# A graph-network kernel: weights applied per visit in the second convolution, projections in seven unequal groups, edge puts in passes' tails

## The chip, the cores and the metric

The kernel runs on one NeuronCore of a Trainium2 chip. The metric is the device time of one execution in microseconds (us), as the median of three runs. The core's engines work from queues of their own: TensorE (PE) multiplies, VectorE (DVE) and ScalarE (ACT) do elementwise work, GpSimd (POOL) issues the indirect DMAs, that is gathers and scatters by a list of row numbers, and SyncE (SP) issues plain DMAs. They wait for each other on semaphores.

## The reference

x has 3125 rows of 256. Four residual layers follow each other, each on the normalized x (`ln` subtracts the row's mean and divides by its standard deviation):

```python
def graph_conv(h, W):                      # 50000 edges, sorted by dst
    return segment_sum((h @ W)[src] * edge_weight[:, None], dst, 3125)

x = x + graph_conv(graph_conv(ln(x), W1), W2)
x = x + top1_moe(ln(x))                    # 8 experts of 489 places, 256 -> 1024 -> 256
h = relu(layernorm(gat(ln(x), 4 heads)))   # attention over the same edges
x = x + gat(h, 1 head)
z = ln(x)                                  # a gate by attention over 32768 other, unsorted edges
g = top2_softmax(mean_of_heads(layernorm(gat(z @ W_gat))))
x = x + sum(g[e] * (gelu(z @ W1[e] + b1[e]) @ W2[e] + b2[e]) for e in 4 experts)
```

A convolution is linear, so the two weights can be put into one product W1 W2, applied at any one place: before, between or behind the two sums over edges.

## The kernel before

Rows lie in 25 tiles (T) of 128. x stays in SBUF as `X`, a second array `ACC` takes sums, `XN` is a third of that size. The phases follow each other, with a barrier of all engines between two (class `Phase`):

- `c0`, the first convolution (`convolve`), on normalized x without weights; beside it `Opening` loads and sorts out everything, `CountEdges` counts the gate's 32768 edges by destination tile, and W1 W2 is put into `W["c1"]`.
- `p1` (`project`, kind "acc"): `ACC` times `W["c1"]`, tile by tile, stored to DRAM as `support[1]`. VectorE has no part in that; it runs `running_sums` there (L908 to L916), one scan over 25 x 256 columns and two passes: the running number of each of the gate's edges in its class.
- `c1`, the second convolution, gathers from `support[1]` and adds into `X`. Ahead of its visits VectorE runs `PlaceEdges` (L950 to L977), which makes the place of each edge from those numbers, and `LaterNeeds` (L770 to L815), which clears `XN`, from which ScalarE's queue stores zeros to DRAM (L796), and waits for them.
- `rt` routes rows to experts, `ex` runs the eight experts, `p2` (first="combine") gathers their rows, adds them to x, normalizes and multiplies for the first attention; `t2` (`attend`) is that attention; `p3` (first="attention") normalizes its result and multiplies; `t3` is the second attention; `gatep` (first="both") adds, normalizes and multiplies for the gate; the last phase does the gate and the four experts.

A convolution is 56 blocks of 7 gathers of 128 rows each, one per GpSimd instruction (`gather_rows`, L488), in seven buffers (DEPTH): block b waits until block b - 7 was used. SyncE (`follow`, L455 to L480) tells TensorE which blocks have landed and GpSimd which buffers are free. A visit is one block for one tile of destinations; a block that spans two tiles has two. There are 80 visits, in pairs, their tiles and blocks read from a table by each engine (`visit_turn`). In a visit VectorE makes seven selection matrices (L1042, L1045), TensorE sums by them (seven products in f32, which the trace shows as 14 instructions, L1089), and VectorE adds the sum from PSUM into the destination (L1052).

`project` takes tiles in five groups (TURNS) of five (U). For a group VectorE does the work ahead of it (`before`, L250 to L270), the moments (L276 to L282) and, after ScalarE's root of the variance (L342), the normalized tiles (L288 to L297). ScalarE works from one list: `root(i + 1)` stands ahead of the first tile of group i, then per tile the copy of the transposed tile (L363) and, three tiles behind, of the result (L368 to L373). TensorE transposes (L407) and multiplies (L415) tile by tile. SyncE stores the first four groups as wholes (L231) and the last five tiles singly (L237).

`put_edges` (L986) scatters the 32768 gate edges to their places, 128 for each of 256 puts. They are shared out by `PUTS`: 16 in rt, 186 in ex, 16 in p2 behind its gathers, 38 in p3 between its groups.

## Time and profile before

| | us |
|---|---|
| median of three runs (3003.48 to 3008.38) | 3003.88 |
| the profiled execution | 3004.68 |
| its span | 3002.9 |
| c0 | 0 to 537.8 |
| p1 | 538.97 to 568.6 |
| c1 | 569.7 to 1069.6 |
| rt | 1070.6 to 1129 |
| ex | 1131 to 1375 |
| p2 | 1376.3 to 1434 |
| t2 | 1435 to 1948.1 |
| p3 | 1949.1 to 2007 |
| t3 | 2008 to 2515.4 |
| gatep | 2516.5 to 2557.5 |
| last | 2558.5 to 3003 |

Over the span TensorE is busy 2088.5 us (70%), GpSimd 2085.2 (69%), VectorE 1662.8 (55%) and ScalarE 574.1 (19%). These are means over phases with different limits: the 40 slices of the page show GpSimd at 7 tenths through both convolutions and both attentions, TensorE at 9 in the last phase. The mean granted clock of TensorE is 0.859 of full speed. A gather's busy time in the profile is followed by a gap that counts as idle, "issue"; a queue of gathers that waits for nothing so reads as 7 tenths.

### The profile page before, as it was taken

How to read it: one execution, taken by the hardware profiler on the slowest of the kernel's cores; microseconds unless marked ns; L12 is line 12 of the kernel's file. 1: busy time of each engine (PE TensorE's matmuls, PEld its weight loads, DVE VectorE, ACT ScalarE, POOL GpSimd, SP SyncE). 2: the span in 40 equal slices, each digit the busy share in tenths (PEclk: the TensorE clock that was granted, in tenths of full speed). 3: DMA queues.
4: the chain of work that ended last, by engine and by line, in shares of the span. 5: the costliest groups of instructions: out<-in, count | busy, mean ns of one | idle time of the engine just before them, and what ended most of it. 6: DMA issues, size and time to landing. Idle time of an engine off the chain costs nothing. (4 is left out here: it accounts for less than half of the span.)

```text
span 3002.9 us, 43756 instructions
## 1 busy us (share of the span) xinstructions
PE 2088.5 (70%) x9295; PEld 1617.9 (54%) x9296; DVE 1662.8 (55%) x5814; ACT 574.1 (19%) x2000; POOL 2085.2 (69%) x2166
## 2 busy tenths in 40 slices
PE   3766666476666668995567777646676766999983
PEld 1555544454455555664355555535555555777762
DVE  6554434754344343225666666676566566566668
ACT  2000000200000031222455555540000003322210
POOL 5777777377777767777677777577777772677770
PEclk9988888788888858997788888878888897999996
DMA  5333333443333332324444544334454443222113
GB/s 165 104 105 104 105 105 105 136 124 105 105 105 104 104 129 69 118 91 78 137 132 130 132 130 132 94 83 132 130 132 130 132 130 109 68 61 62 35 23 113
DMA packets 175240, 321.77 MB, mean 107 GB/s; under 512 B 47748, under 2 KB 116930, under 8 KB 174762
## 3 DMA queue, kind: packets, MB, share of 16 engines
q0 software_dynamic: 94816, 217.12, 27.9%
q1 hardware_dynamic: 75684, 95.53, 10.1%
q10 hardware_dynamic: 4646, 8.09, 0.9%
q8 instruction: 31, 0.51, 0.1%
q14 instruction: 63, 0.52, 0.1%
HBM read 286.59 MB, written 34.00 MB: 107 GB/s over the span
## 5 line engine op out<-in xcount | busy, mean ns | idle before, releaser
L488 POOL DMA_INDIRECT c_G<-support,src_t x784 | 752.7, 960 | 306.2 <-issue 238.3
L488 POOL DMA_INDIRECT t_G<-atable,src_t x784 | 753.0, 961 | 249.6 <-issue 238.3
L1089 PE MATMUL ps<-c_G,c_S 128*128 x2240 | 614.9, 439 | 345.3 <-SPq L472 236.6
L1089 PEld LDWEIGHTS ps<-c_G,c_S 128*128 128x128 f32 x2240 | 489.2, 223 | 470.8 <-issue 388.4
L2074 POOL DMA_INDIRECT la_G<-gtable,last_lst x280 | 273.4, 976 | 149.4 <-issue 85.0
L1405 PE MATMUL ps<-t_G,t_S 128*128 x1120 | 315.2, 441 | 73.2 <-DVE t_S L1326 73.2
L1405 PE MATMUL ps<-t_M,t_S 128*128 128x260 f32 x1120 | 329.8, 457 | 39.2 <-DVE t_M L1348 28.5
L1045 DVE TENSOR_SCALAR c_S<-iota,c_dw 128x128 f32 x1120 | 306.3, 365 | 42.8 <-DVE c_dw L1042 42.8
L986 POOL DMA_INDIRECT fsorted<-rec,put x256 | 253.9, 992 | 83.0 <-issue 80.0
L1405 PEld LDWEIGHTS ps<-t_G,t_S 128*128 128x128 f32 x1120 | 241.8, 222 | 119.2 <-issue 78.2
L1405 PEld LDWEIGHTS ps<-t_M,t_S 128*128 128x128 f32 x1120 | 250.7, 230 | 90.6 <-issue 43.3
L1253 ACT ACTIVATE t_M<-t_G,t_wt 128x64 f32 x960 | 237.7, 334 | 0.0
L1391 PE MATMUL ps<-EDB,t_ST 128*128 x1148 | 54.0, 171 | 219.7 <-DVE t_ST L1276 118.7
L2394 PE MATMUL ps<-last_w,ACC 128*128 128x256 f32 x800 | 192.4, 394 | 5.2 <-DVE la_ys L2220 4.7
L1391 PEld LDWEIGHTS ps<-EDB,t_ST 128*128 128x128 bf16 x1148 | 45.6, 97 | 268.3 <-issue 258.7
L2347 PE MATMUL ps<-XN,last_w 128*128 128x320 f32 (+1 forms) x640 | 183.1, 440 | 0.1
L2394 PEld LDWEIGHTS ps<-last_w,ACC 128*128 128x128 f32 x800 | 149.0, 194 | 26.2 <-issue 7.1
L1326 DVE TENSOR_SCALAR t_S<-iota,t_dw,t_wt 128x128 f32<-128x128 f32 x560 | 151.0, 355 | 0.0
L2347 PEld LDWEIGHTS ps<-XN,last_w 128*128 128x128 f32 x640 | 117.1, 192 | 42.6 <-ACT ACC L2100 4.3
L2100 ACT ACTIVATE ACC<-ps,la_b 128x320 f32<-128x320 f32 (+1 forms) x160 | 83.4, 521 | 281.3 <-PE ps L2347 281.3
L1052 DVE TENSOR_TENSOR X<-X,ps 128x256 f32 x80 | 33.4, 418 | 180.2 <-PE ps L1089 180.2
L1052 DVE TENSOR_TENSOR ACC<-ACC,ps 128x256 f32 x80 | 33.4, 418 | 163.2 <-PE ps L1089 163.1
(382 smaller groups left out, 2440.8 us busy)
## 6 DMA issues: line engine op xcount, KB each, us to landing
t_rows<-drows SPq DMA_DIRECT2D x112, 224.0 KB, 3.4
ew<-in_L_ffn_w_dram SPq DMA_DIRECT2D x16, 1024.0 KB
c_G<-support,src_t POOLq DMA_INDIRECT x784, 2.8
t_G<-atable,src_t POOLq DMA_INDIRECT x784
la_rows<-frows SPq DMA_DIRECT2D x20, 448.0 KB, 3.7
support<-ACC SPq DMA_DIRECT2D x9, 640.0 KB, 3.8
ymix<-la_ys SPq DMA_DIRECT2D x8, 640.0 KB, 3.7
la_G<-gtable,last_lst POOLq DMA_INDIRECT x280
```

What stands on the lines that cost most here:

```text
L488: pool.indirect_dma_start(out=G[:, b % DEPTH, j, :], out_offset=None, in_=table[:, :], in_offset=bass.IndirectOffsetOnAxis(ap=m.src[:, b, ...
L986: pool.indirect_dma_start(out=m.fsorted[:, :], out_offset=bass.IndirectOffsetOnAxis(ap=m.put[:, c:c + 1], axis=0), in_=m.rec[:, c, :], in_ ...
L1045: ins = v.tensor_scalar(S[:, p, j, :], m.iota[:, ds(P * t, P)], dw[:, p, 0, j:j + 1], dw[:, p, 1, j:j + 1], ALU.is_equal, ALU.mult)
L1089: ins = pe.matmul(m.ps[:, p, 0:D], S[:, p, j, :], G[:, ds(b[p] % DEPTH, 1), j, :], start=(j == 0), stop=(j == B - 1))
L1253: ins = act.activation(M[:, p, j:j + 1, C * h:C * h + C], G[:, ds(q, 1), j, C * h:C * h + C], ACT.Copy, scale=wt[:, p, j, h:h + 1])
L1326: ins = v.tensor_scalar(S[:, p, j, :], m.iota[:, 0:P], dw[:, p, j:j + 1], wt[:, p, j, 0:1], ALU.is_equal, ALU.mult)
L1391: ins = pe.matmul(m.ps[:, 2 + p, j * 6 * H:(j + 1) * 6 * H], ST[:, p, j, :], m.EDB[:, ds(t, 1), 0:6 * H], start=True, stop=True)
L1405: ins = pe.matmul(m.ps[:, p, 0:W], S[:, p, j, :], row, start=(j == 0), stop=(j == B - 1))
L2074: pool.indirect_dma_start(out=G[:, q, j, :], out_offset=None, in_=m.gtable[:, :], in_offset=bass.IndirectOffsetOnAxis(ap=lst[:, c, 0:1].bi ...
L2100: act.activation(hid[:, n % 2, g_, hf * HW:hf * HW + cols], m.ps[:, 1 + k % 2, 0:cols], ACT.Gelu, bias=b1[:, FT * e + g_:FT * e + g_ + 1]) ...
L2347: ins = pe.matmul(m.ps[:, 1 + k_ % 2, 0:cols], w1[:, e, k, g_ * P:(g_ + 1) * P], m.XT[:, i, k, HW * hf:HW * hf + cols], start=(k == 0), st ...
L2394: ins = pe.matmul(m.ps[:, 3 + k, (j - j0) * D:(j - j0 + 1) * D], hid[:, n % 2, g_, j * P:(j + 1) * P], w2[:, e, g_, :], start=(g_ == 0), s ...
```

## The change

Four things change. First, p1 is gone. A new `convolve_weighted` stores the unweighted sums of `ACC` at once as `support[1]`, five DMAs on SyncE, gathers from that, and applies `W["c1"]` to each visit's sum: ScalarE copies it out of PSUM, TensorE transposes it in two halves, ScalarE copies that, TensorE multiplies, and VectorE adds the product into `X`, one pair of visits later than before; for that it reads the table of the pair before a second time (`first_of`). Second, the class sums go to VectorE's work at the start of c1, ahead of `PlaceEdges`, and become 25 scans of 256 that begin anew for each class, each with a pass of its own; ones and scan lie in PSUM. Third, projections take their tiles in seven groups of 2, 4, 5, 5, 4, 3 and 2; tiles from number 16 on (counted from zero) are stored singly. Fourth, the puts are shared out anew: 4 behind c1's gathers (where GpSimd first waits for the zeros and the places), 15 in rt, 184 in ex, 14 in p2, 9 behind t2's gathers, 24 in p3, 6 behind t3's.

```diff
-PUTS = (16, 202, 218)
+SIZES = (2, 4, 5, 5, 4, 3, 2)
+LATE = 4
+PUTS = (4, 19, 203, 217, 226, 250)
...
 def project(...):
+    cuts = list(itertools.accumulate((0,) + SIZES))
+    groups = list(zip(cuts, cuts[1:]))
+    late = groups[LATE][0]
+    turn_of = {t: i for i, (a, b) in enumerate(groups) for t in range(a, b)}
...
+                    for i, (a, b) in enumerate(groups):
                         if first == "attention":
                             sp.wait_ge(s_one, i + 1)
+                        for lo, hi in ((a, b),) if b <= late else ((t, t + 1) for t in range(a, b)):
+                            sp.wait_ge(s_out, hi)
+                            sp.dma_start(rows[:, lo:hi, :], m.ACC[:, lo:hi, 0:width]).then_inc(s_dma, 16)
...
-                if order is not None:
-                    running_sums(v, m, order, step)
...
                 for t in range(T):
+                    i = turn_of[t]
+                    if norm and i + 1 < len(groups):
+                        if t == groups[i][0]:
                             root(i + 1)
+                        due_now = groups[i][1] + -(-(t + 1 - groups[i][0]) * SIZES[i + 1] // SIZES[i])
+                        while on_act and scaled < due_now:
+                            scale(scaled)
+                            scaled += 1
                     turn(t)
...
 class LaterNeeds:
     def gpsimd(self, pool, m):
-        pass
+        pool.wait_ge(self.s_zero, 4 * 16)
...
 class CountEdges:
-        step(v.tensor_tensor_scan(tot[:], m.ones[:, 0:T], cnt[:], -1.0, ALU.mult, ALU.add))
-        step(v.tensor_scalar(tot[:], tot[:], 2.0, None, ALU.add))
+        step(v.tensor_scalar(tot[:], cnt[:], 1.0, None, ALU.add))
...
-def running_sums(v, m, o, step):
-    step(v.tensor_tensor_scan(run, m.ones[:, 0:1].broadcast_to([P, T * ECOL]), hot.rearrange("p t c -> p (t c)"), 0.0, ALU.mult, ALU.add))
-    step(v.tensor_tensor(run3, run3, spread(off[:], wide), ALU.add))
-    step(v.tensor_tensor(run3, run3, hot, ALU.mult))
+class RunningSums:
+    def vector(self, v, m):
+        one = m.ps[:, 6, 0:ECOL]
+        run = m.ps[:, 7, 0:ECOL]
+        step(v.memset(one, 1.0))
+        for t in range(T):
+            step(v.tensor_tensor_scan(run, one, hot[:, t, :], 0.0, ALU.mult, ALU.add))
+            step(v.scalar_tensor_tensor(out=out[:, t, :], in0=run, scalar=off[:, t:t + 1], in1=hot[:, t, :], op0=ALU.add, op1=ALU.mult))
...
 class PlaceEdges:
     def gpsimd(self, pool, m):
-        pass
+        pool.wait_ge(self.s_placed, 1)
...
+def convolve_weighted(nc, m, name, table, w, extra, into):
+            def _(sp):
+                for i in range(TURNS):
+                    sp.dma_start(table.rearrange("(t p) c -> p t c", p=P)[:, U * i:U * i + U, :],
+                                 m.ACC[:, U * i:U * i + U, 0:D]).then_inc(s_tab, 16)
+                sp.wait_ge(s_tab, 16 * TURNS)
+                follow(sp, m, s_rows, s_ready, s_mm, 1, s_free)
+            def _(pool):
+                pool.wait_ge(s_tab, 16 * TURNS)
+                gather_rows(pool, m, G, table, s_rows, s_free)
+                for x in beside:
+                    x.gpsimd(pool, m)
+                put_edges(pool, m, 0, PUTS[0], s_eput)
+                pool.wait_ge(s_eput, 16 * PUTS[0])
+            def _(act):
+                for x in beside:
+                    x.load(act, m)
+                def out_of_bank(n, p):
+                    act.wait_ge(s_mm, n + 2)
+                    act.copy(sums[:, p, :], m.ps[:, p, 0:D]).then_inc(s_sums, 1)
+                def turn(n, p):
+                    act.wait_ge(s_tr, n + 1)
+                    act.copy(turned[:, p, :, :], m.ps[:, 2 + p, 0:2 * P].rearrange("p (k n) -> p k n", k=2)).then_inc(s_turned, 1)
...
+            def _(v):
+                for x in beside:
+                    x.vector(v, m)
...
+                with v.Fori(1, turns) as i:
+                    t, b = visit_turn(nc, v, m, i)
+                    place(2 * i, 0, t[1], b[0])
+                    add(2 * i - 2, 0, first_of(i - 1))
+                    place(2 * i + 1, 1, t[2], b[1])
+                    add(2 * i - 1, 1, t[0])
...
+            def _(pe):
+                def turn(n, p):
+                    pe.wait_ge(s_sums, n + 1)
+                    for k in range(2):
+                        ins = pe.transpose(m.ps[:, 2 + p, k * P:(k + 1) * P], sums[:, p, k * P:(k + 1) * P], m.ident[:])
+                def weigh(n, p):
+                    pe.wait_ge(s_turned, n + 1)
+                    pe.wait_ge(s_add, n + 1)
+                    for k in range(2):
+                        ins = pe.matmul(m.ps[:, 4 + p, 0:D], turned[:, p, k, :], w[:, k, :], start=(k == 0), stop=(k == 1))
+                with pe.Fori(1, turns) as i:
+                    t, b = visit_turn(nc, pe, m, i)
+                    sum_up(2 * i, 0, b[0])
+                    weigh(2 * i - 1, 1)
+                    turn(2 * i, 0)
+                    sum_up(2 * i + 1, 1, b[1])
+                    weigh(2 * i, 0)
+                    turn(2 * i + 1, 1)
...
 def attend(...):
             def _(pool):
                 gather_rows(pool, m, G, table, s_rows, s_free)
+                put_edges(pool, m, puts[0], puts[1], s_eput)
+                pool.wait_ge(s_eput, 16 * (puts[1] - puts[0]))
...
-                project(nc, m, "p1", "acc", m.W["c1"], D, table=m.support[1], order=order)
-                convolve(nc, m, "c1", m.support[1], lambda f, S: (PlaceEdges(f, order), LaterNeeds(f, A)), m.XX)
+                convolve_weighted(nc, m, "c1", m.support[1], m.W["c1"], lambda f: (RunningSums(f, order), PlaceEdges(f, order), LaterNeeds(f, A)), m.XX)
...
-            project(nc, m, "gatep", "ln", m.W["gat"], 20, heads=4, first="both", gat=1, on_act=U,
+            project(nc, m, "gatep", "ln", m.W["gat"], 20, heads=4, first="both", gat=1, on_act=True,
```

## Rows read from the trace of the kernel before

**Rows 1.** The page's costliest group: busy us, mean ns | idle before, releaser.

```profile
L488 POOL DMA_INDIRECT c_G<-support,src_t x784 | 752.7, 960 | 306.2 <-issue 238.3
```

**Rows 2.** Timeline, GpSimd in c1: start us, us, operation [idle before <-releaser].

```profile
570.29 0.94 POOL L488 DMA_INDIRECT c_G<-support,src_t  x1 [41.32 <-POOLq L85]
...
1061.83 0.95 POOL L488 DMA_INDIRECT c_G<-support,src_t  x1 [0.30 <-issue]
```

**Rows 3.** Timeline of VectorE from the end of c0 to c1's first placing.

```profile
538.98 13.49 DVE L914 TENSOR_TENSOR_SCAN XN<-ones,order_room 128x6400 f32<-128x6400 f32 x1 [1.16 <-PEq L85]
...
569.70 10.84 DVE L969 TENSOR_REDUCE order_pos<-XN 128x256 f32<-128x6400 f32 x1 [3.51 <-PEq L85]
```

**Rows 4.** Windows: stretch; PE, PEld, DVE, ACT, POOL busy; clock, DMA, GB/s.

```profile
558.00:559.00 1.00, 1.00 (x7) 0.87 (x6) 1.00 (x1) 0.56 (x3) 0.00 (x0) 1.00 0.96 339
607.00:608.00 1.00, 1.00 (x4) 0.82 (x3) 0.90 (x5) 0.00 (x0) 0.70 (x2) 0.50 0.47 123
660.00:760.00 100.00, 61.40 (x230) 48.79 (x231) 42.00 (x151) 0.00 (x0) 75.78 (x80) 0.87 0.36 105
2530.00:2558.00 28.00, 27.29 (x140) 27.16 (x138) 13.42 (x59) 20.06 (x93) 0.00 (x0) 0.50 0.13 42
```

**Rows 5.** Line 231's DMA issues: ns min/median/max, first to last start; then landing us.

```profile
L231 SPq DMA_DIRECT2D support<-ACC x4: 360/364/395, 546.2 to 562.5; - x4
...
DMA to landing us min/median/max: 3.6/3.9/7.3
```

**Rows 6.** Timeline of VectorE in routing: a short scan.

```profile
1092.79 0.34 DVE L1639 TENSOR_TENSOR_SCAN rt_run<-rt_mask,rt_oh 128x88 f32<-128x88 f32 x1
```

**Rows 7.** Timeline of c1's first stretch: zero stores, first sums, first add.

```profile
590.56 0.84 ACTq L796 DMA_DIRECT2D slots<-XN  x2
...
605.81 9.09 PE L1089 MATMUL ps<-c_G,c_S 128*128 x28 [39.26 <-DVE c_S L1045]
...
612.05 0.42 DVE L1052 TENSOR_TENSOR X<-X,ps 128x256 f32 x1 [4.14 <-PE ps L1089]
```

**Rows 8.** Timeline of p1: transposes of two tiles in sequence, and a copy out.

```profile
560.33 0.38 PE L407 MATMUL ps<-ident,ACC 128*128 128x128 f32 x2
...
561.41 0.38 PE L407 MATMUL ps<-ident,ACC 128*128 128x128 f32 x2
...
561.83 0.37 ACT L363 COPY p_xt<-ps 128x256 f32<-128x256 f32 x1 [0.44 <-PE ps L407]
```

**Rows 9.** Timeline of c1's early visits: two pairs of sums, VectorE's table reading.

```profile
626.92 6.31 PE L1089 MATMUL ps<-c_G,c_S 128*128 x28 [1.84 <-DVE c_S L1045]
...
635.03 6.30 PE L1089 MATMUL ps<-c_G,c_S 128*128 x28 [1.80 <-DVE c_S L1045]
...
648.90 0.17 DVE L1042 COPY c_dw<-dw_t 128x14 f32 x1 [1.74 <-issue]
```

**Rows 10.** Timeline of c1's end: the last sums but one, the last add.

```profile
1056.14 9.20 PE L1089 MATMUL ps<-c_G,c_S 128*128 x28 [4.72 <-SPq L472]
...
1069.22 0.42 DVE L1052 TENSOR_TENSOR X<-X,ps 128x256 f32 x1 [3.29 <-PE ps L1089]
```

**Rows 11.** Timeline of GpSimd: first work of p3 and of the last phase.

```profile
1953.65 0.11 POOL L324 MEMSET ACC<- 128x5 f32 x1 [21.34 <-DVEq L260]
...
2567.89 0.95 POOL L2074 DMA_INDIRECT la_G<-gtable,last_lst  x1 [64.40 <-DMA gtable<-iota]
```

**Rows 12.** Timeline of ScalarE's roots in p2, p3 (two of them) and gatep.

```profile
1414.12 0.21 ACT L342 ACTIVATE rstd<-rstd 128x5 f32<-128x5 f32 x1 [3.61 <-DVE rstd L281]
...
1980.87 0.21 ACT L342 ACTIVATE rstd<-rstd 128x5 f32<-128x5 f32 x1 [2.55 <-DVE mean L282]
...
1989.10 0.21 ACT L342 ACTIVATE rstd<-rstd 128x5 f32<-128x5 f32 x1 [2.56 <-DVE mean L282]
...
2527.15 0.21 ACT L342 ACTIVATE rstd<-rstd 128x5 f32<-128x5 f32 x1 [2.35 <-DVE rstd L281]
```

**Rows 13.** Timeline of GpSimd in c0, beside VectorE's building of the visit table.

```profile
57.23 2.26 POOL L488 DMA_INDIRECT c_G<-support,src_t  x1 [0.30 <-issue]
```

More of the change, by code:

```diff
@@ L147, in alloc_edges, with project @@
         m.W[k] = sb(f"W_{k}", [P, 2, n])
-def project(nc, m, name, kind, w, cols, heads=0, table=None, first=None, gat=0, bias=None, scales=(), puts=None, on_act=0, order=None, fetch=None):
+def project(nc, m, name, kind, w, cols, heads=0, table=None, first=None, gat=0, bias=None, scales=(), puts=None, on_act=False, fetch=None):
     full = cols + heads
+    cuts = list(itertools.accumulate((0,) + SIZES))
+    groups = list(zip(cuts, cuts[1:]))
+    late = groups[LATE][0]
+    turn_of = {t: i for i, (a, b) in enumerate(groups) for t in range(a, b)}
     width = cols + 1 if heads == 1 else cols
@@ L180, in project @@
         s_gc = f.sem("gc")
-        s_g = [f.sem(f"g{k}") for k in range(TURNS)] if first == "combine" else None
+        s_g = [f.sem(f"g{k}") for k in range(len(groups))] if first == "combine" else None
         s_par = f.sem("par")
@@ L226, in _ @@
                 if table is not None:
-                    for i in range(TURNS - 1):
-                        sp.wait_ge(s_out, U * (i + 1))
+                    rows = table.rearrange("(t p) c -> p t c", p=P)
+                    for i, (a, b) in enumerate(groups):
                         if first == "attention":
                             sp.wait_ge(s_one, i + 1)
-                        sp.dma_start(table.rearrange("(t p) c -> p t c", p=P)[:, U * i:U * i + U, :],
-                                     m.ACC[:, U * i:U * i + U, 0:width]).then_inc(s_dma, 16)
-                    if first == "attention":
-                        sp.wait_ge(s_one, TURNS)
-                    for t in range(T - U, T):
-                        sp.wait_ge(s_out, t + 1)
-                        sp.dma_start(table.rearrange("(t p) c -> p t c", p=P)[:, t, :], m.ACC[:, t, 0:width]).then_inc(s_dma, 16)
-                    sp.wait_ge(s_dma, 16 * (TURNS - 1 + U))
+                        for lo, hi in ((a, b),) if b <= late else ((t, t + 1) for t in range(a, b)):
+                            sp.wait_ge(s_out, hi)
+                            sp.dma_start(rows[:, lo:hi, :], m.ACC[:, lo:hi, 0:width]).then_inc(s_dma, 16)
+                    sp.wait_ge(s_dma, 16 * (sum(b <= late for a, b in groups) + T - late))
             @block.vector
@@ L290, in scaled @@
                     if on_act:
-                        v.scalar_tensor_tensor(out=nmr[:, U * i:U * i + U], in0=m.mean[:, U * i:U * i + U], scalar=-1.0, in1=r,
+                        v.scalar_tensor_tensor(out=nmr[:, lo:hi], in0=m.mean[:, lo:hi], scalar=-1.0, in1=r,
                                                op0=ALU.mult, op1=ALU.mult).then_inc(s_rc, 1)
-                    for j in range(on_act, U):
-                        t = U * i + j
-                        if i >= 2:
+                        return
+                    for t in range(lo, hi):
+                        if t >= 2 * U:
                             v.wait_ge(s_tr, t - 2 * U + 1)
@@ L304, in _ @@
                     moments(0)
-                    for i in range(TURNS):
-                        if i + 1 < TURNS:
+                    for i in range(len(groups)):
+                        if i + 1 < len(groups):
                             before(i + 1)
                         scaled(i)
-                        if i + 1 < TURNS:
+                        if i + 1 < len(groups):
                             moments(i + 1)
                 elif norm:
-                    for i in range(TURNS):
+                    for i in range(len(groups)):
                         before(i)
@@ L319, in _ @@
                 lo, hi = puts if puts is not None else (0, 0)
[L320 to L321 removed]
+                cut = [lo + (hi - lo) * k // T for k in cuts]
+                for i, (a, b) in enumerate(groups):
                     if first == "attention":
                         pool.wait_ge(s_div, i + 1)
[L324 removed]
+                        pool.memset(m.ACC[:, a:b, D:D + 1], 1.0).then_inc(s_one, 1)
                     if first == "combine":
[L326 removed]
+                        for t in range(a, b):
                             pool.indirect_dma_start(
@@ L976, in vector @@
         step(v.scalar_tensor_tensor(out=pos[:], in0=hif[:], scalar=float(FCH), in1=pos[:], op0=ALU.mult, op1=ALU.add))
-        step(v.tensor_copy(m.put[:], pos[:]))
+        v.tensor_copy(m.put[:], pos[:]).then_inc(self.s_placed, 1)
+        v.wait_ge(self.s_placed, 1)
     def tensor(self, pe, m):
@@ L1169, in vector, with attend @@
         step(ins)
-def attend(nc, m, name, H, table, late):
+def attend(nc, m, name, H, table, late, puts):
     one = H == 1
@@ L1203, in attend @@
         s_free = f.sem("free")
+        s_eput = f.sem("eput")
         s_col = f.sem("col")
```

190 lines of the change are left out of this document (136 added, 54 removed).

## The prediction, made before the changed kernel ran

> **What bounds the kernel now.** I read the page's groups by cost first: GpSimd's 784 gathers of the two convolutions are the costliest line [rows 1], and its idle time stands nearly all ahead of phases. Then GpSimd's own timeline in the second convolution (c1) [rows 2]: 392 gathers from 570.29 to 1061.83, one each 491.54/391 = 1.257 us (a row's 0.95 plus 0.30 of issue), with nothing missing between them. So c1 lasts as long as its gathers, and they begin after an idle time of 41.32 us. VectorE's timeline tells what lies in that idle time [rows 3]: the first convolution is over 1.16 us before 538.98, then comes p1, the multiplication of 25 tiles by W, whose stores the gathers read. Where GpSimd bounds a phase, other engines' work is free until it reaches GpSimd's pace; what counts is when gathers start, whether they are ever held up, and the tail behind the last one. The three other projections run tile by tile, and ScalarE's roots show which tiles' moments they wait for.
>
> **The change part by part.** All on the profiled run, 3004.68 us: 0.8 above the median of 3003.88, and 1.8 more than its own span of 3002.9, which no edit touches.
>
> *Start of c1's gathers.* p1 goes; the unweighted sums are stored at once. The stores are 25 x 128 x 256 x 4 B = 3.28 MB, beside 0.54 MB of small loads. While p1 stored, a stretch of 1 us moved 339 GB/s [rows 4]; 3.82 MB take 11.3 us. A store of 0.66 MB landed 3.9 us after issue [rows 5], of which 1.9 are its bytes at that rate, so 2.0 are fixed; issue takes 0.36. Gathers can start at 538.98 + 0.4 + 11.3 + 2.0 = 552.6 in place of 570.29: **-17.7 us** (at twice the fixed time -15.7; at the shortest landing, 3.6, -18).
>
> *What VectorE prepares.* The class sums were one scan over 6400 (13.49 us) and two passes beside p1's TensorE; now 25 scans of 256 and 25 passes run ahead of the placing. A scan of 88 took 0.34 [rows 6], one of 6400 13.49 [rows 3]: 2.08 ns an element and 0.16 fixed, so 0.69 for 256. A 128x256 pass with one operand in PSUM took 0.42 [rows 7]. With some 0.07 for two handshakes a step costs 1.18, all 25 29.5: 538.98 to 568.7 with the memset. Before, placing began at 569.70, so it is 1 us earlier. Bounds: at the scan's rate for the second pass too, or with 0.1 more of each of the 50, 5 to 7 us more; nothing excludes a gain of some 4 (handshakes hidden).
>
> *Does that hold up GpSimd?* It can: there are seven buffers of seven gathers, and the eighth block, at 552.6 + 49 x 1.257 = 614.2, needs the first sum. ScalarE must first see its zero stores landed: issued at 590.56 before [rows 7], a microsecond earlier now. They move 4.3 MB beside the gathers; at 607 the core still moved 123 GB/s, against 105 of gathers alone [rows 4]. I put their end at 608 and ScalarE free at 610. The first sum comes from VectorE's selection, at 604.8 by the row of 605.81 [rows 7], and takes about 6 of the two visits' 9.09 us, since the clock there is 0.50 [rows 4], 1.2 GHz: done at 611, needed at 614.2. The sum alone frees the buffer, so ScalarE doesn't delay it. **0**, with some 3 us of cover; behind that each us of lateness is a us of stall.
>
> *c1's visits.* Each gets two transposes, a copy out on both sides and two multiplications by W. p1 did just that per tile: its tiles followed at 561.41 - 560.33 = 1.08 us [rows 8], at clock 0.98 to 1. Two visits' sums take 6.31 [rows 9], a pair 6.31 + 2.16 = 8.5, with the turn of the loop 9.2 to 10.2. VectorE has a second reading of the visit table, bounded by the first, 1.74 [rows 9]; now it paces the catching up at 635.03 - 626.92 = 8.1 us a pair, so 9.0 to 9.9. GpSimd delivers a pair of visits (80 visits, 392 gathers) each 2 x 392/80 x 1.257 = 12.3. Hidden, **0**. The copies of ScalarE (0.37 [rows 8]) have 0.86 of multiplying between them. From 611, 40 pairs of 9.9 would end at 1007, so the lag of some 50 us is made up in c1; 11.0 a pair would be the limit.
>
> *c1's tail.* The last block but one was ready at 1056.14; from there two visits took 9.20, at low clock again, and the end was 1069.22 + 0.42 [rows 10]. Now it is ready at 1038.4. 9.2 for its visits, 2.2 for their products, up to 1 of loop, 3.3 for the last sum, then transposes 0.2, copy 0.5, product 1.1, add 0.5: 1056.4, with handshakes 1057.0, against 1069.64. So the tail grows by some 5 (4 to 10, if the products run at half clock) and c1 gains **-12.6** (-7 to -15). The four edge puts behind the gathers take 4 x 1.26 = 5 us and land near 1051, inside this tail; without that cover they'd cost 6.
>
> *Puts.* Their price is an indirect DMA's 1.26 (as a gather [rows 2]). The experts' 186 are the longest queue there, about level with the last stores: two fewer, **-0.7** (0 to -2.5). Routing has one fewer, behind a wait: 0. GpSimd stood idle 21.34 us before p3 [rows 11], to which nine puts in t2's tail add 11.3 and their landing of some 4 [rows 5]; before the last phase it stood idle from 2503.5 [rows 11], and t3 ended at 2515.4: six puts, 7.5 and 4. 0, and up to 3 each if they outlast the tail. The new waits stand last in GpSimd's queues; only the phase's end is behind them.
>
> *Groups of 2, 4, 5, 5, 4, 3, 2.* A root stands on ScalarE ahead of the first tile of the group before its own. In p2 the fourth root, at 1414.12 [rows 12], needs 20 tiles combined and has 15 tiles behind it. Now the root that needs 20 tiles (the fifth) has 14 behind it: one tile of about 1.1 (p1's cadence [rows 8]), and 0.5 for tile-wise stores later in step: **-1.6** (-3 to 0). In p3 VectorE bounds: 8.22 us from the fourth root to the fifth [rows 12]. The fifth, at 1989.10, has ten tiles behind it. Seven groups add two fixed shares of some 1.85 (an estimate: nine small passes of about 0.2, as the root's 0.21), and the last root then comes near 1994.2 with five tiles behind it: 5.1 later (two shares and the two handshakes to ScalarE), five tiles of 1.1 fewer, **-0.4** (-2 to +3, as VectorE has more to do). In gatep the first tiles go sooner, but the third root, which needs 11 tiles, stands ahead of the third tile at about 2529.5, where the second, for ten, stood at 2527.15 [rows 12], ahead of the first; behind it TensorE is full at clock 0.50 [rows 4], so the delay nets **+0.7** (-0.5 to +2.3). Single late stores: nothing but the last of them is waited for, 0.
>
> Sum: -12.6 - 0.7 - 1.6 - 0.4 + 0.7 = **-14.6**, 2990.1 for the profiled run, 2989.3 for the median; I say 2989.
>
> **The rivals.** *A late first sum.* The preparation takes longer by x, and GpSimd stalls for x - 3. With every one of the 50 steps at 0.8 it is 40 us, 11 more, and 8 of stall: 2997; at 16 more, all of c1's gain is gone, 3002. For it: the step's two prices come from other shapes, and the zero stores come later by the same amount. Against: both prices lie on one line with long and short rows. 0.13.
>
> *VectorE slows the gathers.* In the first convolution a gather beside VectorE's passes with two SBUF operands took 2.26 us in place of 0.95 [rows 13]. The class sums now lie beside the first 16 us of gathers, some 13; at the mean of the two, 1.6, and 0.30 of issue, only 8.5 go, so 5.6 us are lost (8 at 2.26 throughout): 2995. Against: each of the new steps has one operand in PSUM, and beside c1's adds, of that kind, gathers kept 75.78/80 = 0.95 [rows 4]. 0.08. The Trainium skill, "SBUF — State Buffer", section "Who interferes with whom", says that a VectorE instruction with two SBUF inputs contends with a GpSimd one that reads SBUF, and one with at most one doesn't; [rows 13] agrees with the first half, and by the second this rival falls away.
>
> *TensorE paces c1 (slower).* It decides in c1's visits: with round trips to ScalarE in each, TensorE is granted 0.50, as in gatep, where it held 0.50 though busy 27.3 of 28 us [rows 4], and as in c1's first pairs. A pair is then 9.1 [rows 7] + 2 x 2 + 0.7 = 13.8, over GpSimd's 12.3, and c1 ends at 611 + 40 x 13.8 = 1163. A mixed clock gives less: at 12.0 a pair c1 ends at 1091 and the whole at 3023. Slower than before begins at a pair of 11.7 (611 + 468 = 1079, 9.4 behind the old end, less 2.0 gained elsewhere). Against: from 660 to 760 the granted clock was 0.87 with 61% busy [rows 4], and more work is in it now. 0.09. Between 11.0 and 11.7 it eats the gain: 0.04, 2997.
>
> That the change doesn't do what it says is no case of its own: p1 and its 31 us ahead of the gathers are gone by the program.
>
> **How the numbers follow.** Forecast 0.66, its own range 2982 to 2995. Late sum 0.13 (2993 to 3003), slowed gathers 0.08 (2995), pair near its limit 0.04, slower 0.09. From 2981 to 3000 lie nine tenths of the forecast, all slowed gathers, and two thirds of the late sums: 0.8. A measurement of this kernel can tell about 0.2%, 6 us, from no change: faster means below 2997.9. That is the forecast, the slowed gathers and half of the late sums, 0.81; same 0.10, slower 0.09.
>
> **What would show it.** Right: c1's first gather near 552.6 after c0's end at 537.8; 392 gathers at 1.257 without a gap; a first sum before the eighth block is asked for; c1's last add near 1057; clock near 0.9. Wrong: an idle GpSimd near 614, gathers of over 1 us near 560, pairs over 11 us from 700 on, or an edge put that ends a phase.

## The result and the profile after

The changed kernel took 2988.47 us (2985.58 to 2990.41, four runs), the kernel before 3003.68 beside it: a ratio of 0.9946, 95% interval 0.9931 to 0.9961. The forecast was 2989, from -14.6 on the profiled run, and the profiled run of the changed kernel took 2990.20, 14.48 less than that of before. So sum and sign are right; whether the terms are is another question, and the phases answer it. That the two agree to 0.1 us is luck: the differences in the last column below add up to -11.0, and the medians of two sets of runs differ by 15.2 and 18.8 us. In the profiled runs, the lengths between first instructions of phases, with a second profile of each kernel from the experiments below:

| stretch | before, two profiles | after, two profiles | forecast | mean difference |
|---|---|---|---|---|
| c0, to its last add | 537.81, 534.75 | 537.50, 538.34 | 0 | +1.6 |
| p1 and c1, to GpSimd's first instruction in routing | 532.81, 532.15 | 521.22, 520.51 | -12.6 | -11.6 |
| routing | 60.74, 60.73 | 60.73, 60.76 | 0 | 0.0 |
| experts | 245.65, 245.17 | 243.89, 244.13 | -0.7 | -1.4 |
| p2, to the first gather of t2 | 58.82, 58.16 | 57.34, 56.50 | -1.6 | -1.6 |
| t2 | 513.29, 511.41 | 515.04, 513.34 | 0 | +1.8 |
| p3, to the first gather of t3 | 59.49, 58.55 | 56.22, 56.02 | -0.4 | -2.9 |
| t3 | 507.90, 507.97 | 507.89, 507.54 | 0 | -0.2 |
| gatep | 42.30, 42.31 | 43.26, 43.26 | +0.7 | +1.0 |
| last, from TensorE's first product | 444.09, 442.60 | 444.71, 446.60 | 0 | +2.3 |

c0 has one small instruction less and is the same kernel otherwise; the other profiles shown below have it 534.0 to 538.6 us long. So a difference of 2 in c0, t2 or the last phase is no finding here, one of 0.5 in routing or gatep is.

The start of c1 in the changed kernel, GpSimd's timeline (start us, us, operation, idle before and its releaser):

```profile
554.38 0.94 POOL L487 DMA_INDIRECT c_G<-support,src_t  x1 [26.70 <-DMA support<-ACC]
...
1046.55 0.95 POOL L487 DMA_INDIRECT c_G<-support,src_t  x1 [0.31 <-issue]
1047.81 0.99 POOL L1010 DMA_INDIRECT fsorted<-rec,put  x1 [0.30 <-issue]
...
1058.72 0.15 POOL L1687 IOTA rt_node<- 128x25 f32 x1 [6.12 <-POOLq L87]
```

Against [rows 2]: the first gather 15.91 us earlier, 391 intervals in 492.17 us (1.259 each, 491.54 before), the last 15.28 earlier. Behind it routing begins 12.17 us later, where it was 1070.62 - 1061.83 = 8.79 before: that is the tail's growth, 3.4. What VectorE, TensorE and ScalarE did from 538 to 613:

```profile
538.75 0.27 DVE L932 MEMSET ps<- 128x256 f32 x1 [1.25 <-PEq L87]
539.06 0.70 DVE L934 TENSOR_TENSOR_SCAN ps<-ps,order_room 128x256 f32<-128x256 f32 x1
539.79 0.48 DVE L935 SCALAR_TENSOR_TENSOR XN<-ps,order_off,order_room 128x256 f32<-128x256 f32 x1
...
570.37 10.85 DVE L992 TENSOR_REDUCE order_pos<-XN 128x256 f32<-128x6400 f32 x1
...
606.16 6.01 PE L1241 MATMUL ps<-c_G,c_S 128*128 x14 [69.32 <-DVE c_S L1202]
612.64 0.44 PE L1249 MATMUL ps<-ident,c_sums 128*128 128x128 f32 x2 [0.46 <-ACT c_sums L1170]
...
612.21 0.37 ACT L1170 COPY c_sums<-ps 128x256 f32<-128x256 f32 x1 [538.79 <-PE ps L1241]
```

A class step is 0.70 + 0.48 and 540.31 - 539.06 = 1.25 in all (forecast 0.69 + 0.42 + 0.07 = 1.18); placing begins at 570.37 (568.7). The first sum begins at 606.16 (604.8) and is done at 612.17 (611). ScalarE's first copy follows at 612.21, so its zero stores held up nothing. The eighth block was due at 554.38 + 49 x 1.2535 = 615.8 (1.2535 us is a gather and its gap while nothing is waited for), and GpSimd has no gap there.

### The profile page after: what moved, and what is told of

Read it like the earlier page. It is cut to its first block and busy times, and to the rows that moved or that the text cites. A ratio compares the mean times of both kernels' runs of the same rounds, so it can differ in the third digit from the quotient of the medians.

```text
span 2987.8 us, 45169 instructions
## 1 busy us (share of the span) xinstructions
PE 2118.2 (71%) x9625; PEld 1653.8 (55%) x9626; DVE 1671.8 (56%) x5897; ACT 617.8 (21%) x2116; POOL 2088.1 (70%) x2168
## 5 line engine op out<-in xcount | busy, mean ns | idle before, releaser
L1113 PE MATMUL ps<-c_G,c_S 128*128 x1120 | 312.2, 445 | 139.4 <-SPq L471 90.2
L1241 PE MATMUL ps<-c_G,c_S 128*128 x1120 | 273.7, 398 | 163.8 <-DVE c_S L1202 69.3
L1589 PE MATMUL ps<-t_G,t_S 128*128 x1120 | 322.1, 449 | 71.8 <-DVE t_S L1510 71.8
L1113 PEld LDWEIGHTS ps<-c_G,c_S 128*128 128x128 f32 x1120 | 248.6, 226 | 202.4 <-issue 159.4
L1241 PEld LDWEIGHTS ps<-c_G,c_S 128*128 128x128 f32 x1120 | 214.2, 197 | 204.8 <-issue 175.3
L1170 ACT COPY c_sums<-ps 128x256 f32<-128x256 f32 x80 | 29.8, 373 | 866.3 <-PE ps L1241 866.3
```

Source lines behind the costliest of these rows:

```text
L1113: ins = pe.matmul(m.ps[:, p, 0:D], S[:, p, j, :], G[:, ds(b[p] % DEPTH, 1), j, :], start=(j == 0), stop=(j == B - 1))
L1241: ins = pe.matmul(m.ps[:, p, 0:D], S[:, p, j, :], G[:, ds(b % DEPTH, 1), j, :], start=(j == 0), stop=(j == B - 1))
L1589: ins = pe.matmul(m.ps[:, p, 0:W], S[:, p, j, :], row, start=(j == 0), stop=(j == B - 1))
```

## The experiments

Whole times of one kernel differ by more than the small terms: before had runs from 2994 to 3014 us in the sets below. So the verdicts rest on lengths of phases.

**The changed kernel again**, unaltered.

> The changed kernel once more, unaltered, for its spread and a second profile. In its four runs it took 2985.58, 2986.74, 2990.20 and 2990.41 us, so perhaps two levels some 4 us apart, where the kernel before had three runs within 0.8 us. Theory A: one phase has two courses (a stretch of TensorE's clock that is granted early or late), so that a second profile differs from the first in one phase alone by 3 to 5 us, or is the same. Theory B: the spread is small amounts over all phases; then two profiles differ by under 1.5 us in each.

Ratio 0.994 (0.9927 to 0.9954), 2981.0 us beside 2999.84. No single phase differs by 3 to 5 us; the last phase does by 1.9, t2 by 1.7, the others by less than 1. That is nearer theory B, though two phases exceed its 1.5. But four of the six runs took 2980.3 to 2981.1 us and two 2988.1 and 2988.9, and the profiled one is of the longer kind, as the first profile (2990.2) was. So what makes the short runs short isn't shown, and theory A isn't ruled out.

**The kernel before again**, for a second profile.

> The kernel before once more, for a second profile of it. Eight profiles of kernels with the same first convolution show it 534.0 to 538.6 us long, so whole times of single profiles can't be compared to better than 4 us; lengths of phases can. Theory: c1 with p1, from c0's last add to routing, again 532.8 (within 0.7), the experts 244.6 to 245.7, p2 58.5 to 59.2, p3 58.9 to 59.5, gatep 42.3. If c1 comes 2 us away from 532.8, the gain of 12.6 that the phases show is as uncertain as that.

The ratio to the other runs of before is 1.0001 (0.9991 to 1.0012). p1 and c1 take 532.15, so the gain in c1 stands to within 0.7; p2 (58.16) and p3 (58.55) are some 0.4 under what was expected.

**One part alone, and one part undone.** `weights_alone` keeps only the removal of p1 with its product per visit and the class sums, `groups_undone` takes back the groups, `puts_undone` the shares of puts:

```diff
 groups_undone:
-SIZES = (2, 4, 5, 5, 4, 3, 2)
+SIZES = (5, 5, 5, 5, 5)
 puts_undone:
-PUTS = (4, 19, 203, 217, 226, 250)
+PUTS = (0, 16, 202, 218, 218, 256)
 weights_alone: both
```

> Only p1's removal, the product per visit and the class sums in c1; the groups of five and the old shares of puts (16, 186, 16, 38) stand. By the prediction's terms: c1 ends 12.6 us earlier, by the two profiles 11.9, and nothing else moves, so 2991 to 2992. Rival: the changes in later phases (3 us by the profiles) come from c1's earlier end and not from groups and puts; then 2988 to 2989 as with all parts.

> The changed kernel with five groups of five and the last five tiles stored singly, as before; the rest as changed. By the prediction's terms (p2 -1.6, p3 -0.4, gatep +0.7) it is 1.3 us slower than the changed kernel, by the profiles (p2 -1.5, t2 and p3 together -1.5, t3 and gatep together +1.1) 1.9: 2989.5 to 2990.5. In the profile p2 is 1.5 longer, gatep 1 shorter. Rival: p3's part comes from the fewer puts between its groups (24 for 38); then p3 stays as it is and the whole is 0.5 slower.

> The changed kernel with the old shares of puts: 16 in routing, 186 with the experts, 16 in p2, 38 in p3, none behind gathers; the rest as changed. By the prediction's term the experts' phase is 0.7 us longer (0 to 2.5), by the profiles 1.8, and p2 and p3 don't move: 2989 to 2990.5. If two puts are the whole price at 1.26 each it is 2.5 in the experts' phase; if the last stores bound that phase it is 0. Rival: puts between p3's groups hold up its ones, so p3 is longer too, by 1 to 3.

Ratios to before: 0.9952 (0.994 to 0.9964), 0.9947 (0.9933 to 0.996) and 0.9959 (0.9947 to 0.9971); their intervals overlap with each other, so the phases decide (profiled runs, us):

| | c1 | experts | p2 | p3 | gatep |
|---|---|---|---|---|---|
| before (two) | 532.81, 532.15 | 245.65, 245.17 | 58.82, 58.16 | 59.49, 58.55 | 42.30, 42.31 |
| weights_alone | 519.95 | 244.67 | 59.20 | 58.92 | 42.31 |
| puts_undone (new groups, old puts) | 520.22 | 244.63 | 55.79 | 58.59 | 43.28 |
| groups_undone (old groups, new puts) | 519.74 | 243.90 | 58.54 | 57.21 | 42.31 |
| after (two) | 521.22, 520.51 | 243.89, 244.13 | 57.34, 56.50 | 56.22, 56.02 | 43.26, 43.26 |

c1's gain is there without the other parts, and p2 and p3 don't move with it: the rival of `weights_alone` falls. The groups are worth -2.1 in p2 (mean of four profiles with the old and three with the new; -2.5 with all ten that have the new) and cost 0.96 in gatep, whichever puts. `groups_undone` also takes back the single stores of tiles 16 to 19, so the two aren't told apart. In the experts' phase the two puts fewer give 0.5 to 0.8 in this table, but not surely: of the ten profiles with the new puts two took 244.62 and 244.68, as long as with the old; the mean of the ten is 244.0, so -0.65 in a phase that spreads over 1.45. Another 0.8 between 245.4 before and 244.65 came with the new c1 alone, and its cause is open.

p3 is the surprise: with old puts the new groups change it by 0 to -0.9, with new puts by -1.0 to -1.2; the puts by themselves -1.3 to -2.6. That is the size of the rival of `puts_undone`, but not its way: the last of the ones (which GpSimd writes once per group) were written at 50.77 us into p3 there, ahead of TensorE's last multiplication (51.42). Three things make up the difference, and the first is GpSimd's queue. In the kernel before, then with old puts and new groups, then in the changed kernel, GpSimd around the end of p3:

```profile
2003.32 0.96 POOL L986 DMA_INDIRECT fsorted<-rec,put  x1 [0.30 <-issue]
2008.61 0.99 POOL L488 DMA_INDIRECT t_G<-atable,src_t  x1 [4.33 <-POOLq L85]
```

```profile
1984.83 0.96 POOL L1010 DMA_INDIRECT fsorted<-rec,put  x1 [0.30 <-issue]
1988.55 0.99 POOL L487 DMA_INDIRECT t_G<-atable,src_t  x1 [2.76 <-POOLq L87]
```

```profile
1979.22 0.96 POOL L1010 DMA_INDIRECT fsorted<-rec,put  x1 [0.30 <-issue]
1991.94 0.99 POOL L487 DMA_INDIRECT t_G<-atable,src_t  x1 [11.77 <-POOLq L87]
```

With 38 puts GpSimd works until 2.8 to 4.3 us before the next phase begins; behind twelve puts in a tail (below) the next phase came 2.15 behind the last. So its queue ends the phase or comes near it. With 24 it is idle 11.77. From TensorE's last multiplication to the next phase it is 7.16 us with the new groups and 38 puts and 5.28 with 24.

TensorE's part gets shorter too: its last multiplication ended 53.15 us into p3 before, 51.15 with 24 puts and the old groups, and 50.94 in the changed kernel. The second thing is in VectorE's small passes. Line 281 (128x5) took 370 ns on average before, its counterpart with 24 puts and the old groups 200:

```profile
L281 DVE TENSOR_SCALAR rstd<-p_mv 128x5 f32<-128x5 f32 x5 | 1.9, 370 | 0.2
```

```profile
L283 DVE TENSOR_SCALAR rstd<-p_mv 128x5 f32<-128x5 f32 x5 | 1.0, 200 | 0.2
```

The mean of 200 is one of 317 and four of 170. The slow ones all began 0.56 to 0.61 us into a put and ended 0.03 before it did; with 38 puts and the new groups one of seven was slow (352). So it is how pass and put fall together, not the number of puts. The roots followed each other at 8.07 us, where [rows 12] had 8.22, and the last one came 0.8 sooner (39.22 us into p3 for 39.99). The third is TensorE's clock. The windows from 41 to 44 us into p3 (columns as in [rows 4]), before, in `before_again`, and with 24 puts and the old groups:

```profile
1990.12:1993.12 3.00, 3.00 (x9) 2.40 (x10) 1.30 (x4) 3.00 (x15) 2.16 (x3) 0.56 0.04 6
```

```profile
1983.37:1986.37 3.00, 3.00 (x16) 2.58 (x17) 1.26 (x4) 3.00 (x16) 2.12 (x3) 1.00 0.02 1
```

```profile
1969.33:1972.33 3.00, 3.00 (x19) 2.54 (x18) 0.40 (x2) 3.00 (x16) 0.29 (x1) 1.00 0.11 38
```

The granted clock was 0.56 before and 0.62 in `weights_alone`, 1.00 in the others. From the last root to the last multiplication it was 13.17 us in those two and 11.93 in `before_again`, with the same puts, and in `groups_undone`: this 1.2 of the 2 us is not the puts'. Where the clock stood at 1.00 there, the puts are worth 1.3 with the old groups (58.55 to 57.21) and 2.4 to 2.6 with the new, and the new groups 0 with the old puts and -1.0 to -1.2 with the new.

**VectorE's preparation made longer.**

```diff
-        for t in range(T):
+        for t in list(range(12)) + list(range(T)):
             step(v.tensor_tensor_scan(run, one, hot[:, t, :], ...
```

> The changed kernel with the first 12 of the 25 class steps done twice, 12 x 1.255 = 15.1 us more of VectorE ahead of c1's first visit. c1, from c0's last add to routing's first GpSimd instruction, took 521.2, 520.5, 520.0, 519.7 and 520.2 us in five profiles that have the new c1. Theory (the prediction's): the first sum (done at 612.2) is needed by the eighth block, due at 554.4 + 49 x 1.2535 = 615.8, so there are some 3.5 us of cover and the other 11.5 are a stall of GpSimd near 616; c1 takes 532. Rival: the cover is larger, since gathers that landed late let TensorE catch up; then GpSimd has no gap and c1 takes 520.5.

```profile
554.36 0.94 POOL L487 DMA_INDIRECT c_G<-support,src_t  x1 [25.73 <-DMA support<-ACC]
627.70 0.94 POOL L487 DMA_INDIRECT c_G<-support,src_t  x1 [11.58 <-SPq L452]
```

The theory: a gap of 11.58 at the eighth block, of which 0.30 is the usual one (11.5 expected), and no further gap of that kind. c1 takes 530.04, 2 less than said: gathers ran faster here, 490.5 us without the stall where the changed kernel had 492.2, and began 1.1 sooner behind c0's last add. The cover in front of the stall is 15.1 less 11.3 to 11.6, some 3.5 to 3.8 us.

**The class steps with all operands in SBUF.**

```diff
-        one = m.ps[:, 6, 0:ECOL]
-        run = m.ps[:, 7, 0:ECOL]
-        step(v.memset(one, 1.0))
+        one = m.ones[:, 0:1].broadcast_to([P, ECOL])
+        run = self.o.pos[:]
```

> The changed kernel with the class steps' ones and running numbers in SBUF and not in PSUM, so that each of VectorE's 50 instructions has two operands in SBUF. Rival of the prediction (such passes slow gathers beside them): the 13 gathers until 570 take 1.6 us and more in place of 0.95, and c1 gets up to 5.6 us longer, 524 to 526. Other theory: the lists that GpSimd reads are short, gathers keep 0.95 and c1 takes 520.5. The steps themselves keep about 0.70 + 0.48 by both, unless VectorE is the one that waits.

```profile
551.86 1.17 POOL L487 DMA_INDIRECT c_G<-support,src_t  x1 [22.56 <-DMA support<-ACC]
...
559.60 0.94 POOL L487 DMA_INDIRECT c_G<-support,src_t  x1 [0.30 <-issue]
560.84 0.95 POOL L487 DMA_INDIRECT c_G<-support,src_t  x1 [0.31 <-issue]
...
559.20 0.48 DVE L934 SCALAR_TENSOR_TENSOR XN<-order_pos,order_off,order_room 128x256 f32<-128x256 f32 x1
559.72 0.69 DVE L933 TENSOR_TENSOR_SCAN order_pos<-ones,order_room 128x256 f32<-128x256 f32 x1
```

Gathers keep 0.95 but for the first, which took 1.17; the steps keep their 0.69 and 0.48, and c1 takes 519.60. The prediction's rival of slowed gathers falls: in the changed kernel they kept 0.94 to 0.95, and here it costs 0.2 us. Whether PSUM spares them anything is another question. A class step takes 1.25 us and so does a gather with its gap: from the second on, each gather met the steps at nearly the same points (a scan began 0.10 to 0.16 us behind the start of each), so these 0.95 are one alignment seen many times. The first gather began 0.13 behind the start of a pass and took 0.22 more; in the kernels with ones and scan in PSUM it began 0.09 to 0.68 behind one, and took 0.94 to 0.95 in all eleven profiles. That speaks for PSUM, on the strength of one gather. The second operand of these steps is also 2-byte numbers, so the next run has both in f32.

**Passes with two f32 operands beside gathers.**

```diff
+        for t in range(25):
+            step(v.tensor_tensor(self.o.pos[:], m.iota[:, 0:ECOL], m.iota[:, ECOL:2 * ECOL], ALU.add))
```

> The changed kernel with 25 additions more on VectorE, 128x256 with both operands f32 in SBUF, behind the class steps and ahead of the placing (some 11 us from 570 on, their result is overwritten). With class steps whose second operand is 2-byte numbers in SBUF, gathers beside them kept 0.95 us. Theory: two f32 operands in SBUF do slow gathers, as 1.15 us beside a pass of that kind at 583 in the changed kernel hints; then gathers from 570 to 581 take 1.1 to 1.5. Rival: nothing slows them, 0.95 throughout. By both, the first sum comes 11 us later and GpSimd stalls for 7 to 8 near 616.

```profile
568.03 0.95 POOL L487 DMA_INDIRECT c_G<-support,src_t  x1 [0.30 <-issue]
569.29 1.09 POOL L487 DMA_INDIRECT c_G<-support,src_t  x1 [0.30 <-issue]
570.68 1.07 POOL L487 DMA_INDIRECT c_G<-support,src_t  x1 [0.31 <-issue]
...
580.33 1.07 POOL L487 DMA_INDIRECT c_G<-support,src_t  x1 [0.30 <-issue]
581.70 0.94 POOL L487 DMA_INDIRECT c_G<-support,src_t  x1 [0.30 <-issue]
```

Nine gathers take 1.07 to 1.09 in place of 0.95: such passes do slow them, by 0.12 each and 1.1 us in all, just below what was said (1.1 to 1.5). These passes took 0.43 us each. In c0 the seven gathers around the 2.26 of [rows 13] took 1.15 to 2.26, beside passes of 0.52 to 1.61 us; that longer passes cost a gather more fits both, but no run varies the length alone. The stall was 6.03 us.

The Trainium skill, "SBUF — State Buffer", section "Who interferes with whom", says that a VectorE instruction with two SBUF inputs contends with a GpSimd instruction that reads SBUF. The f32 passes agree (1.07 against 0.95). Beside the class steps in SBUF, which also have two such inputs, the first gather agrees (1.17) and the later ones show nothing (0.95), all at one alignment; whether that or the 2-byte operand spared them, no run tells. The prediction's other half, that an instruction with at most one such input doesn't contend, is too wide: the section excepts the modes that use both ports, and the passes of line 281, with one input, did wait beside puts (370 ns against 170); whether they ran in such a mode no run shows.

**Without the product.** The weights of the convolution are left out: transposes, copies and multiplications by W are gone from c1's visits, the sums are added from PSUM as in c0. The loop of VectorE is c0's again:

```diff
                     place(2 * i, 0, t[1], b[0])
-                    add(2 * i - 2, 0, first_of(i - 1))
+                    add(2 * i - 1, 1, t[0])
                     place(2 * i + 1, 1, t[2], b[1])
-                    add(2 * i - 1, 1, t[0])
+                    add(2 * i, 0, t[1])
...
                     sum_up(2 * i, 0, b[0])
-                    weigh(2 * i - 1, 1)
-                    turn(2 * i, 0)
                     sum_up(2 * i + 1, 1, b[1])
-                    weigh(2 * i, 0)
-                    turn(2 * i + 1, 1)
```

> The changed kernel without the product by W in c1: sums are added as they are, so transposes, copies and products (the weights of the convolution) are left out; stores, class sums and puts stand. Theory A (the product costs only its tail): behind the last gather's issue the add ended 11.2 us later in the changed kernel and 7.8 in the kernel before, so c1 gets 3.4 shorter, 517, and nothing else changes. Theory B: the product also keeps TensorE's granted clock up (0.94 to 1.0 with it, 0.84 to 0.87 without); then the sums at the end run slower and c1 gets only 1 to 2.5 shorter, with the clock back near 0.85. Theory C (TensorE already paces c1): c1 gets shorter by more than 5.

Windows of c1 (stretch, busy time of PE, PEld, DVE, ACT, POOL, granted clock, DMA share, GB/s), first without the product, then with it:

```profile
760.00:860.00 100.00, 65.92 (x224) 51.95 (x224) 42.38 (x156) 0.00 (x0) 75.63 (x81) 0.83 0.36 104
860.00:960.00 100.00, 67.99 (x232) 53.53 (x233) 39.32 (x144) 0.00 (x0) 75.64 (x80) 0.82 0.37 105
```

```profile
760.00:860.00 100.00, 78.97 (x370) 66.43 (x368) 46.97 (x169) 13.78 (x37) 75.86 (x80) 1.00 0.36 105
860.00:960.00 100.00, 73.41 (x321) 61.15 (x320) 40.47 (x147) 12.30 (x33) 75.67 (x80) 0.95 0.36 104
```

From the last gather (1041.52) to routing (1050.42) it is 8.90 us, against 12.17: the product costs 3.3 us of tail, which is theory A (3.4), and gathers are paced alike. c1 took 515.49, 1.5 less than theory A had it; its gathers began 1.3 us sooner after c0 than the changed kernel's. The clock is higher with the product, as theory B has it (0.95 and 1.00 for 0.82 and 0.83), but not in the tail: the last visit's sum took 3.28 us without the product and 3.26 with it.

**Twelve puts in c1's tail.**

```diff
-PUTS = (4, 19, 203, 217, 226, 250)
+PUTS = (12, 19, 203, 217, 226, 250)
```

> The changed kernel with 12 edge puts behind c1's gathers in place of 4, and 7 in routing in place of 15. Theory (the prediction's): the tail behind the last gather covers about six; twelve end at 1047.8 + 12 x 1.27 = 1063.0 by the changed kernel's times, and a phase that ended with puts (p3 before) began the next 4.3 us behind the last, so routing begins 8.6 us later than its 1058.7 and c1 takes 528.8; routing itself isn't shorter, its puts are hidden. Rival: puts need not be waited for long and routing gets shorter by what c1 loses: the sum of both stays 581.

```profile
1045.35 0.99 POOL L1010 DMA_INDIRECT fsorted<-rec,put  x1 [0.30 <-issue]
...
1059.34 0.96 POOL L1010 DMA_INDIRECT fsorted<-rec,put  x1 [0.31 <-issue]
1062.45 0.15 POOL L1687 IOTA rt_node<- 128x25 f32 x1 [2.15 <-POOLq L87]
```

c1 takes 527.02, routing 60.76 as ever. So the puts past the cover are paid in full, and those taken out of routing bring nothing. Routing begins 2.15 us behind the last put and not 4.3, which is about the 1.8 that the expectation had too much. Four puts end at 1050.1 here; the tail without more would end at 551.60 + 492.5 + 12.2 = 1056.3, less 2.15: four puts have 4 us of cover to spare, the tail holds about seven.

**The small loads later.**

```diff
             def _(act):
+                act.wait_ge(s_tab, 16 * TURNS)
                 for x in beside:
                     x.load(act, m)
```

> The changed kernel with the six small loads of attention weights (0.54 MB, in rows of 64 B to 1 KB) issued after c1's table has landed, not beside its stores. From c0's last add to the first gather five profiles show 16.9, 15.5, 16.6, 16.0 and 16.4 us. Theory: the loads share the DMA engines with the stores (between 544 and 547 the core moved only 151 to 234 GB/s with engines busy), so gathers start 1.5 to 2 us earlier, at 14.5, and c1 takes 518.8. Rival: the time is five issues one behind another on SyncE (5.5 us) and the landing of the last; then it stays at 16.3. The loads are needed by VectorE only near 591.

The windows of 1 us while the table was stored, in the changed kernel (loads beside it), then with loads later:

```profile
544.00:545.00 1.00, 0.00 (x0) 0.00 (x0) 0.93 (x3) 0.00 (x0) 0.00 (x0) 0.50 0.62 178
545.00:546.00 1.00, 0.00 (x0) 0.00 (x0) 0.96 (x2) 0.00 (x0) 0.00 (x0) 0.50 1.01 234
546.00:547.00 1.00, 0.00 (x0) 0.00 (x0) 0.93 (x3) 0.00 (x0) 0.00 (x0) 0.50 0.93 151
```

```profile
543.00:544.00 1.00, 0.00 (x0) 0.00 (x0) 0.93 (x3) 0.00 (x0) 0.00 (x0) 0.50 1.03 345
544.00:545.00 1.00, 0.00 (x0) 0.00 (x0) 0.96 (x2) 0.00 (x0) 0.00 (x0) 0.50 1.03 362
545.00:546.00 1.00, 0.00 (x0) 0.00 (x0) 0.93 (x3) 0.00 (x0) 0.00 (x0) 0.50 0.63 218
```

The first gather comes 546.43 - 534.01 = 12.4 us after c0's last add, not 14.5: with the loads beside the stores it was 15.5 to 16.9 in ten profiles. So they cost 3.1 to 4.5 us, about twice the theory. c1 takes 516.66, though the earlier gathers now meet the first sum too late:

```profile
608.89 0.94 POOL L487 DMA_INDIRECT c_G<-support,src_t  x1 [1.12 <-SPq L452]
```

**A version made of what the runs showed.** The loads later; the 24 small passes of `LaterNeeds` behind the first two selections, so that the first sum comes sooner; gatep in five groups of five.

```diff
+                act.wait_ge(s_tab, 16 * TURNS)
...
                 place(0, 0, t[1], b[0])
                 place(1, 1, t[2], b[1])
+                beside[-1].products(v, m)
...
+    sizes = (U,) * TURNS if name == "gatep" else SIZES
```

> The changed kernel with three edits by what the runs showed: the small loads behind the landing of c1's table (gathers 4 us earlier), the 24 small passes of the later weights (9 us of VectorE) behind the first two selections and not ahead of them, so that the first sum comes 9 us earlier and the stall of 1.1 us that the earlier gathers met is gone, and gatep in five groups of five (42.3 for 43.3, and 0.1 in the phase behind it). Expected: c1 515.5 for 520.2, gatep and what follows 1.1 shorter, 5.8 us in all: a ratio to the kernel before of 0.9925 where the changed kernel had 0.994 to 0.9946. Rival: the earlier start is given back by the catching up or the tail; then c1 takes 518 and more.

Ratio 0.9928 (0.9915 to 0.9941), where 0.9925 was expected. The first sum begins at 591.63, GpSimd has no gap, gatep takes 42.31. But c1 takes 518.90 and not 515.5, which is what the rival said (518 and more): behind the last gather, at 1040.46, it is 13.93 us and not 12.2. Shortly before, TensorE waited 3.10 us for a block and then ran that sum at a lower clock (0.66 from 1035 to 1040), 4.97 us where the same 14 products took 3.28 at the changed kernel's end:

```profile
1034.82 4.97 PE L1247 MATMUL ps<-c_G,c_S 128*128 x14 [3.10 <-SPq L472]
```

The two visits behind it ran at 1.00 again, 1.7 late, so 1.7 of the gain is given back in the tail. By phases it is some 2 us better than the changed kernel, not 5.8; why the whole came out as expected all the same isn't shown, and its interval and the changed kernel's overlap.

## Why the prediction was right, point by point

- **Start of the gathers**: -17.7 was forecast, -15.9 came (554.38). The kernels with this start and the loads beside it have it 15.5 to 16.9 us after c0's last add, where the forecast's 552.6 - 537.8 gives 14.8. The mis-sized part is the price of the small loads, put at 0.54 MB by the rate of the big stores (1.6 us); `loads_later` measured 3.1 to 4.5. The stores alone are 12.4, inside what was reckoned (13.2). The landing in [rows 5] is not of these stores: of line 231 the trace has it only for p2's, of about the same size, and in `loads_later` the five of c1 took 4.1 to 7.4 us each.
- **VectorE's preparation and the stall**: each figure within 1.7 us, and the structure shown by `prep_longer`, stall for delay beyond 3.5 to 3.8 us of cover (3 forecast). The rival of a late first sum had the right mechanism and the wrong size: the steps cost 1.25 and not 1.6.
- **Visits hidden**: shown. Gathers run through with and without the product, and the rival of a TensorE that paces c1 falls: its clock rose to 0.94 to 1.00 (0.84 to 0.87 before) rather than fell to 0.50. A pair took 623.70 - 613.07 = 10.6 when TensorE began to catch up and 10.3 after that, just above the 9.2 to 10.2 reckoned and under the limit of 11.
- **c1's tail**: +5 forecast, +3.4 measured. The step that is off priced two visits at 9.20, the row of before at a lower clock; the sums at the end took 3.26 to 3.28 each:

```profile
1050.06 1.03 PE L1256 MATMUL ps<-W_c,c_turned 128*128 128x256 f32 x4
1050.92 0.38 PE L1249 MATMUL ps<-ident,c_sums 128*128 128x128 f32 x2
1051.14 3.26 PE L1241 MATMUL ps<-c_G,c_S 128*128 x14
...
1055.94 1.13 PE L1256 MATMUL ps<-W_c,c_turned 128*128 128x256 f32 x4 [0.46 <-ACT c_turned L1175]
...
1057.34 0.42 DVE L1209 TENSOR_TENSOR X<-X,ps 128x256 f32 x1 [1.29 <-PE ps L1256]
```

  Too much gain at the start (1.8) and too much loss at the end (1.6) nearly cancelled: that c1 came out at -11.6 for -12.6 is luck as far as these two go.
- **Puts**: experts some -0.65 by the parts (0.7 forecast), inside that phase's spread; routing 0, tails hidden. Where the puts were taken from was priced in the experts' phase only, and the 14 fewer in p3 were put at nothing. This is the step that failed: they are worth 1.3 to 2.6 us, because 38 kept GpSimd's queue going to 2.8 to 4.3 us before the next phase and held up VectorE's small passes.
- **Groups**: p2 -1.6 forecast, -1.6 between the pairs of profiles and -2.1 between the means above; p3 -0.4 against 0 with the old puts and -1.0 to -1.2 with the new, where the clock is the same; gatep +0.7 against +0.96, the same to 0.02 in every profile.
- **t2**: 0 was forecast, and +1.8 between the pairs is inside its own spread. But its 392 gathers spanned 494.3 to 495.5 us in the five profiles that lack the new groups or the new puts, and 496.2 to 497.3 in eight of the nine that have both; the ninth, `no_product`, had 495.3. So some of the gain of p2 may be lost there. The cause is open.
- **The sum**: c1 gave 1.0 less than forecast, p3 2.5 more and the experts 0.7 more, and c0, t2 and the last phase, put at 0, were 1.6 to 2.3 longer. In the mechanism the prediction was right on c1, which is most of the change; its total is closer than its terms.

## What to carry to other kernels

Where a queue of gathers bounds a phase, price a change by three things: when the first can go, whether any is held up, and what lies behind the last; the rest is hidden, and a run that lengthens the cover's work by a known amount shows how much is left. Price small loads beside large stores by a measured window, not by their bytes. And when work is moved out of a phase's queue, see in the trace whether that queue was what ended the phase.

## What the runs showed of the hardware

- Six loads of 0.54 MB in short rows (64 B to 1 KB), beside stores of 3.28 MB, kept the DMA engines busy (0.93 and 1.01) at 151 and 234 GB/s, where the stores alone moved 345 to 362: the gathers that wait for these stores began 3.1 to 4.5 us later.
- A wait of TensorE can cost more than its length: in `improved`, after 3.10 us of idling, 14 products took 4.97 us at a granted clock of 0.66 (1035 to 1040); after 1.74 us they took 3.28.
- One kernel's phase can be 1.2 us longer by where the clock falls: 0.56 granted from 41 to 44 us into p3 before, 1.00 in its second profile.
- VectorE's 128x5 pass took 0.32 to 0.38 us where it began 0.56 to 0.61 us into a put, and ended with it; otherwise it took 0.17 to 0.21, and a gather took 1.07 us beside VectorE's two-operand f32 passes of 0.43 us in place of 0.95: the two engines slow each other, by little here.
- Gathers and class steps of the same 1.25 us run in step, so a row of unslowed gathers beside them is one alignment and not many.
- Phases that no edit touches differ between executions by up to 4.6 us (c0: 534.0 to 538.6).
